# Softmax of a self attention: one wide exponential a pair of items against sixteen, one a head, with the maximum as bias and the row sum left by ScalarE

### Which function is being tuned?

```python
q = jnp.einsum('bsc,hcd->bhsd', xn, wq)
k = jnp.einsum('btc,hcd->bhtd', yn, wk)
v = jnp.einsum('btc,hcd->bhtd', yn, wv)
a = jax.nn.softmax(jnp.einsum('bhsd,bhtd->bhst', q, k) * D ** (-0.5), axis=-1)
if causal:
    mask = (jnp.arange(t)[None, :] > jnp.arange(s)[:, None]).astype(a.dtype)
    a = a * mask
o = jnp.einsum('bhst,bhtd->bhsd', a, v)
o = o.transpose(0, 2, 1, 3).reshape(x.shape[0], x.shape[1], H * D)
x_out = x + o @ li1_w + li1_b
h = jax.nn.gelu(_ln(x_out, ln3_g, ln3_b) @ li2_w + li2_b, approximate=False)
return x_out + h @ li3_w + li3_b
```

### Which lines change?

VectorE no longer subtracts the maximum from the scores. It multiplies the maxima of the pair (128x16) by minus the score scale into `bias`. ScalarE takes, for each of 16 heads, one exponential of 64 columns straight from the PSUM bank into `prob`, with the head's column of `bias` as bias operand; each leaves its row sum in a column of `den`. VectorE's row sum goes. The banks are now free when the exponentials are done, so three of TensorE's waits count `exped` instead of `shifted`. `THIS` is the number of chained steps of VectorE in a group.

```diff
--- before.py
+++ after.py
@@ -502,6 +502,7 @@
         queries = sb("queries", [P, H // 4, GN])
         att = sb("att", [P, 2, H // 4, P])
         mx = sb("mx", [P, 2, H])
+        bias = sb("bias", [P, 2, H])
         den = sb("den", [P, 2, H])
         rden = sb("rden", [P, 2, H])
         prob = sb("prob", [P, GT, H, S])
@@ -638,7 +639,7 @@
                 tt = nc.vector.tensor_tensor
                 four = lambda b: ps[:, b, :].rearrange("p (i c) -> p i c", i=GT)
 
-                THIS, LATE = 14, 6
+                THIS, LATE = 10, 6
 
                 def walk(order, x):
                     y = x - 1
@@ -649,10 +650,9 @@
                             dve.wait_ge(scored, x * pairs + (p + 1))
                             sc = ps[:, 2 * (p % 2):2 * (p % 2) + 2, :].rearrange("p k (h t) -> p (k h) t", t=S)
                             step(nc.vector.tensor_reduce(mx[:, p % 2, :], sc, AX.X, ALU.max))
-                            tt(prob[:, p, :, :], sc, spread(mx[:, p % 2, :], [P, H, S]), ALU.subtract).then_inc(shifted, 1)
+                            nc.vector.tensor_scalar(bias[:, p % 2, :], mx[:, p % 2, :], -SCORE_SCALE, None, ALU.mult).then_inc(shifted, 1)
                         elif stage == "normalise":
                             dve.wait_ge(exped, x * pairs + (p + 1))
-                            step(nc.vector.tensor_reduce(den[:, p % 2, :], prob[:, p, :, :], AX.X, ALU.add))
                             step(nc.vector.reciprocal(rden[:, p % 2, :], den[:, p % 2, :]))
                             tt(prob[:, p, :, :], prob[:, p, :, :], spread(rden[:, p % 2, :], [P, H, S]), ALU.mult).then_inc(normed, 1)
                         elif stage == "item":
@@ -718,7 +718,10 @@
                     for stage, p in order:
                         if stage == "exp":
                             act.wait_ge(shifted, x * pairs + (p + 1))
-                            act.activation(prob[:, p, :, :], prob[:, p, :, :], ACT.Exp, scale=SCORE_SCALE).then_inc(exped, 1)
+                            for h in range(H):
+                                last = act.activation(prob[:, p, h, :], ps[:, 2 * (p % 2) + h // 8, S * (h % 8):S * (h % 8) + S], ACT.Exp,
+                                                      bias=bias[:, p % 2, h:h + 1], scale=SCORE_SCALE, accum_out=den[:, p % 2, h:h + 1])
+                            last.then_inc(exped, 1)
                         elif stage == "probs":
                             act.wait_ge(probs_turned, x * pairs + (p + 1))
                             if p >= 2:
@@ -772,7 +775,7 @@
                             if p == 0:
                                 pe.wait_ge(xy_ready, (x + 1) * 2 + 2)
                                 if not (isinstance(x, int) and x < 0):
-                                    pe.wait_ge(shifted, x * pairs + pairs)
+                                    pe.wait_ge(exped, x * pairs + pairs)
                             if p >= 4:
                                 pe.wait_ge(items_by_act, (x + 1) * ITEMS + (p - 3))
                                 pe.wait_ge(items_by_dve, (x + 1) * ITEMS + (p - 3))
@@ -791,7 +794,7 @@
                                 pe.wait_ge(items_by_act, x * ITEMS + ITEMS)
                                 pe.wait_ge(items_by_dve, x * ITEMS + ITEMS)
                             else:
-                                pe.wait_ge(shifted, x * pairs + (p - 1))
+                                pe.wait_ge(exped, x * pairs + (p - 1))
                             for q in range(H // 4):
                                 for u in range(2):
                                     b = 2 * p + u
@@ -850,7 +853,7 @@
                             turn(n0, q_turned)
                         elif stage in AHEAD:
                             if (stage, p) == ("query", 0):
-                                pe.wait_ge(shifted, GROUPS * pairs)
+                                pe.wait_ge(exped, GROUPS * pairs)
                             ahead.put(pe, *item_of(stage, p))
 
                 passes(pe, ON_PE, walk, LAST_ON_PE, END_ON_PE)
```

### Where does the old version spend its time?

The page is one execution under the profiler, slowest core; times in us unless marked ns, Lnnn a source line. Parts: engine busy times, 40 slices in busy tenths (PEclk is TensorE's granted clock), DMA queues, the critical chain, the costliest instruction groups (busy, mean ns, idle before and its releaser), DMA issues. The chain is left out here.

```text
span 1613.1 us, 26195 instructions
## 1 busy us (share of the span) xinstructions
PE 1432.4 (89%) x10361; PEld 694.8 (43%) x10361; DVE 1062.5 (66%) x2094; ACT 726.4 (45%) x872; POOL 562.7 (35%) x449
## 2 busy tenths in 40 slices
PE   4687776598999999999999999999999885989798
PEld 3455445233333333333333333333333452566557
DVE  8667878677866666566566576576565047577574
ACT  1445543244455555555555555545554321333334
POOL 5213216233564434434434335335342023314130
PEclk9989888699999999999999999999999897999999
DMA  7000000031021121022022021121120000000000
GB/s 127 1 1 1 0 0 22 29 79 44 25 54 36 33 54 46 23 55 51 18 55 50 25 55 44 29 51 44 29 50 8 21 8 7 1 1 14 7 1 14
DMA packets 75780, 48.84 MB, mean 30 GB/s; under 512 B 39432, under 2 KB 66704, under 8 KB 75664
## 3 DMA queue, kind: packets, MB, share of 16 engines
q1 hardware_dynamic: 73776, 47.23, 12.2%
q10 hardware_dynamic: 1888, 0.01, 0.1%
HBM read 30.04 MB, written 1.18 MB: 19 GB/s over the span
## 5 line engine op out<-in xcount | busy, mean ns | idle before, releaser
L1426 ACT ACTIVATE cross_expd<-banks 128x1024 f32<-128x1024 f32 x384 | 386.7, 1023 | 411.5 <-PE banks L1494 409.8
L1511 PE MATMUL banks<-cross_expd,keys 128*64 128x512 f32 (+1 forms) x1664 | 399.5, 603 | 6.8 <-ACT cross_expd L1426 1.0
L1494 PE MATMUL banks<-ahead_q,ahead_ctx_T 64*128 64x512 f16 x3072 | 388.2, 378 | 4.0 <-DMA ahead_q<-ahead_max_rows 2.0
L1106 DVE TENSOR_REDUCE ahead_part_max<-banks 128x1 f32<-128x512 f32 x256 | 175.7, 686 | 195.2 <-PE banks L1053 194.0
L1494 PEld LDWEIGHTS banks<-ahead_q,ahead_ctx_T 64*128 64x128 f16 x3072 | 152.7, 94 | 154.0 <-DMA ahead_q<-ahead_max_rows 27.5
L1511 PEld LDWEIGHTS banks<-cross_expd,keys 128*64 128x64 f32 (+1 forms) x1664 | 106.8, 136 | 184.7 <-issue 151.1
L1107 DVE TENSOR_REDUCE ahead_part_max<-banks 128x1 f32<-128x512 f32 x256 | 174.1, 680 | 0.0
L957 POOL TENSOR_TENSOR keys<-keys,context_mean 128x832 f32<-128x832 f32 x32 | 50.6, 1581 | 343.7 <-DVE context_mean L990 343.6
L1053 PE MATMUL banks<-ahead_ctx_T,ahead_q 64*128 64x512 f16 (+1 forms) x1024 | 151.6, 331 | 15.8 <-DVE ahead_part_max L1107 11.2
L966 POOL TENSOR_TENSOR context_rstd<-context_var,minus_half 128x13 f32<-128x13 f32 x32 | 77.7, 2427 | 171.9 <-DVE context_var L996 171.8
L1053 PEld LDWEIGHTS banks<-ahead_ctx_T,ahead_q 64*128 64x128 f16 x1024 | 42.6, 94 | 209.7 <-DVE ahead_part_max L1107 102.3
(11 more groups left out here) (255 smaller groups left out, 2011.4 us busy)
## 6 DMA issues: line engine op xcount, KB each, us to landing
ahead_q<-keys SPq DMA_DIRECT2D x120, 128.0 KB, 2.4
keys<-in_ctx SPq DMA_DIRECT2D x32, 384.0 KB
keys<-inverse_rows SPq DMA_DIRECT2D x64, 128.0 KB, 3.0
prep_x<-in_x SPq DMA_DIRECT2D x4, 256.0 KB, 4.3
li_a<-in_L_xattn_a_li_w SPq DMA_DIRECT2D x4, 256.0 KB, 4.2
ahead_q<-ahead_max_rows SPq DMA_DIRECT2D x64, 2.0 KB
attended<-in_L_ffn_expert_w SPq DMA_DIRECT2D x1, 1024.0 KB, 6.9
inverse_den<-attended SPq DMA_DIRECT2D x64, 2.0 KB, 2.0
```

The costliest lines, as they stand in the source:

```text
L1106: reduce(part_max[:, k, 0:1], bank, AX.X, ALU.max).then_inc(done, 1)
L1426: act.activation(expd[:, e:e + 2, 512 * (j % 2):512 * (j % 2) + 512], two, ACT.Exp, scale=SCORE_SCALE / QUERY_SCALE).then_inc(exp_done, 1)
L1494: last = nc.tensor.matmul(ps[:, SCORE + 2 * k + r, :], ctx_T[rows, slot_of(i), at:at + P], q[rows, slot_of(i), 512 * half:512 * half + 512 ...
L1511: last = nc.tensor.matmul(ps[CY * half:CY * half + CY, SUM, :], ctx_n[0:m, slot_of(i), j, :], expd[0:m, k, 512 * half:512 * half + 512], s ...
```

### How fast was the old version?

| | before |
|---|---|
| time, median of 3 | 1613.96 us (1613.91 to 1614.03) |
| the profiled execution: time, span | 1614.86 us, 1613.1 us |
| mean granted TensorE clock | 0.956 |
| busy, whole span | PE 1432.4, DVE 1062.5, ACT 726.4, POOL 562.7 us |
| the self attention's softmax, first to last use of its tile | 65.2 to about 275 us |
| its third group, scores to scores | 170.6 to 228.7 us, 58.1 us |
| 164 to 212 us: busy of 48 | PE 36.4, DVE 38.3, ACT 21.0, POOL 11.5 us; PE clock 0.86 |
| ScalarE in a group, between the first exponential and the end of the next features, besides exponentials | four gelus of 0.69, two table loads of 1.28, one copy of 1.01, two features of 0.80 us: 7.9 us |

### What did the forecast say?

The prediction took ScalarE's sixteen exponentials a pair to set each group: 18.5 us more, less about 4 of VectorE's relief, 14 us a group, 11 in the first, 53 in all; 1667 us, between 1634 and 1702.

### What happened to the run time?

The kernel now needs 1.7% more time.

The changed kernel takes 1641.24 us (median of 4, 1640.6 to 1644.76) against 1613.99 us before: ratio 1.0171, 95% interval 1.0153 to 1.0189, or 27 us more. The profiled span is 1638.9 us against 1613.1 us.

What follows compares the result with a forecast made beforehand.

Steps and rivals of the forecast that it cites:

- The path: First third of each group's period of about 58 us: VectorE nearly gapless before; afterwards ScalarE's row takes 37 us, 18.5 more.
- the price of one exponential: ScalarE, per head: 0.25 us plus 0.1 to 0.2 us for the row sum leaving, about 0.42 us; 27 us a group.
- The waits: ScalarE before the features: about 2 us waiting for hidden products, which stand behind scores that wait for exponentials.
- VectorE's relief after the items: From the next items' start to the output product: VectorE's shorter work gives back about 4 of 9 us.
- Nothing behind the stage absorbs it: After the changed stage: nothing there can absorb the added 14 us a group, 11 in the first, 53 in all.
- The rival: Set up for the experiments: the cost is TensorE refilling score banks only after the exponentials; no chance given.
- The way to the other side: Strongest counter-case: exponentials pipeline to 0.18 us each, 2.9 us a pair; VectorE's relief wins 2 us a group, ending at 1606 us.

### Why the direction was right and the size was not

**Main cause.** The kernel became 27 us slower because sixteen small exponentials with their accumulator reads occupy ScalarE for 4.64 us a pair where one wide exponential took 1.06 us, on the stretch that ends with the next group's features. With VectorE's work nearly unchanged and the banks held until the exponentials are done in both, going from one exponential of 1.11 us to sixteen of 4.64 us moved the kernel from 12.0 us below the time before to 27.8 us above it: 39.8 us.

**What VectorE's relief was worth.** Dropping the subtraction (1.22 us a pair) gives 12.0 us, measured with one wide exponential straight from the banks, its bias the maximum over all heads, and the row sum left on VectorE: 1602.69 us. Dropping the row sum gives little once the exponentials are long: the same sum, added again into a spare tile, gave 1642.63 us against 1641.24, and in the traces 3.3 us more in the four groups, for 19 us of sums. So 39.8 us of cost less 12.0 us of relief are 27.8 us with the sum kept, and 27.3 us were measured without it.

**The path: right.** The forecast said that VectorE's nearly unbroken run sets the group before, and that ScalarE would take over: exponentials, gelus, table loads, copy and features in a row. The trace after shows that row, 29.4 us with waits of 2.6 us in it. VectorE, busy for 17.29 of the 18.49 us of this stretch before, is busy for 11.96 of its 29.38 us after and waits 3.17 us for ScalarE at one place.

**The step that failed: the price of one exponential.** The forecast put it at 0.42 us, 6.7 us a pair and 27 us a group; it is 0.29 us, 4.64 us a pair and 18.6 us a group. These 8 us a group are more than the whole miss in the third group, where 14 us were forecast and 7.1 us came; smaller errors, below, went the other way. Over the kernel the forecast was 53 us more and 27 were measured. At the measured 10 to 12 us of kernel for each us a pair, the 2.1 us too many are some 22 to 24 of these 26 us. By the forecast's own sum each us a pair would cost 16 us of kernel, four pairs in four groups; why less arrives was not tested.

Two parts of the price were off. The ACTIVATE was priced at 0.25 us and takes 0.20 us of ScalarE before its read; the wide exponentials of the trace before already show part of this, 1.02 us for 1024 columns from the banks (the cross attention's) and 1.06 us from SBUF. The read of the accumulator, for which the trace before had no row, was put at 0.1 to 0.2 us and advances the engine by 0.09 us: the step is 0.29 us with the reads and 0.20 us where the sixteen exponentials leave no row sum (that kernel took 1627.6 us). The wide exponential from the banks, in the kernel before:

```profile
L1426 ACT ACTIVATE cross_expd<-banks 128x1024 f32<-128x1024 f32 x384 | 386.7, 1023 | 411.5 <-PE banks L1494 409.8
```

The Trainium skill ("ScalarE: Activation LUTs", What ACT_TABLE_LOAD costs) gives an ACTIVATE as 186 ns + 0.833 ns a column, about 93 ns more for a bias operand, and says that neighbours overlap by about 93 ns; the estimate by that page for an exponential of 64 columns without bias is 239 ns, 146 ns after the overlap. Where VectorE kept its subtraction and the sixteen exponentials read SBUF without a bias operand, the rows show 0.24 us, and 0.15 us to the read behind it, so the trace agrees. With bias the estimate is 332 ns, or 239 ns after the overlap; the chip's 0.31 us and 0.20 us, read from the banks, are below both, and the measurement decides.

**The waits: nearly right in size, for a wrong reason.** The forecast set 2 us for ScalarE's waits on the hidden products; 2.6 us came. Its reason was that these products stand behind scores that wait for exponentials. In the third group the held scores were done by 197.72 us (194.79 and 2.93), and TensorE then stood idle 3.80 us until the first gelu released the hidden products at 201.51 us. What grew is their length: TensorE, idle for ScalarE, had a mean granted clock of 0.70 in that stretch against 1.00, and four products took 3.78 us against 1.98 us, 1.8 us more, as much as the waits grew (from 0.8 us). That the size came near is luck.

**VectorE's relief after the items: too large.** The forecast took 4 us off the way from the next items to the output product. In the third group this way shrank by 1.0 us, from 9.0 to 8.1: VectorE now waits there for TensorE's item products (2.09 and 1.80 us), so that most of its shorter list is of no use. The group got 2.8 us back elsewhere, which the forecast had not named: 1.5 us behind the output product, and 1.3 us at its first scores, where the same 32 products took 3.67 us at a granted clock of 1.00 in place of 4.98 us at 0.59. So 10.9 us later features less 3.8 us give the 7.1 us of this group; that the sum returned, 3.8 us, is near the forecast 4 is luck too.

**Nothing behind the stage absorbs it: not contradicted.** The unchanged rest of the kernel took 3.3 us less in the trace after, but between the traces of all kernels here it varies by 7 us without following the changes.

**The rival, that TensorE's wait for the exponentials makes the cost,** is not borne out as the main cause: with the subtraction kept, the banks freed as before and sixteen exponentials of 0.24 us, the kernel still took 1632.2 us, 18.9 us more than before, and with one exponential and the banks held it was faster than before. A few us for the hold are not excluded by the times; in the trace it delays ScalarE once, by 0.53 us.

**The way to the other side was priced too kindly.** The forecast said that exponentials of 0.18 us each, 2.9 us a pair, would make the change a gain of 8 us. The measured line crosses zero near 2.1 us a pair (12.0 us of gain at 1.11 us, 12 us of loss for each further us), which is 0.13 us an exponential, and at 2.9 us a pair it gives some 9 us of loss, less the 0 to 3 us that the row sum is worth. Even without the reads an exponential takes 0.20 us. These points are interpolated between runs with the row sum on VectorE; no kernel was run there.

### What carries over to other kernels?

Splitting a wide ScalarE instruction to get a bias or a row sum a head pays a fixed price for each piece: here 0.29 us for 64 columns, where the columns themselves are worth 0.05 us. Count the pieces against the VectorE pass that goes (two of 1.2 us here against 3.6 us), and ask which engine sets the stretch after the move: a pass taken from an engine that then waits is worth little (0 to 3 us here for 19 us of row sums). Where a coarser statistic does, as one maximum a row for all heads, the wide instruction can have its bias too, and that form was the fastest of all here, 1602.69 us. It holds only for inputs whose heads have maxima near enough to each other that no head's exponentials vanish.

### What did the runs show of the hardware?

A row sum on ScalarE is a second instruction, whose row says 0.19 us but which moves the next start by 0.09 us only. In an unbroken run of 32 heads read from the banks with a bias operand, the durations of the rows grow (0.31 to 0.50 us for the ACTIVATE, 0.19 to 0.40 us for the read) while the starts keep a step of 0.29 us; read from SBUF without a bias operand they stay at 0.24 and 0.19 us. Starts, not durations, give the cost. Why they grow, and which of the two differences matters, was not tested.

VectorE's scaling of 16 columns takes 0.17 us, but up to 1.3 us when it starts inside GpSimd's mask. The timeline of the kernel whose sixteen exponentials leave no row sum:

```profile
189.83 2.34 POOL L618 TENSOR_TENSOR self_prob<-self_prob,later 128x1024 f32<-128x1024 f32 x1 [19.95 <-DVE self_prob L658]
...
190.92 1.28 DVE L653 TENSOR_SCALAR self_bias<-self_mx 128x16 f32<-128x16 f32 x1
```

It ends at 192.20 us, 0.03 us after the mask. The Trainium skill ("SBUF — State Buffer", Who interferes with whom) has it that a `tensor_scalar` can enter a mode that takes the port pair shared with GpSimd, and that whoever issues first blocks the other for the whole instruction; this row agrees. In the changed kernel two of the sixteen were caught (the longest 0.69 us); in the run without the reads five were, and the sixteen came to 8.4 us in all against the 2.8 us of undisturbed ones. Only two of these five had an exponential right behind them, both in the first group, 2.2 us of the 12.4 us that this run lies above before; the one shown ended 5.6 us ahead of its exponential, which ScalarE began at 197.78 us behind its gelus.
